# Two of 25 gathered columns in the first message-passing layer move from GpSimd's indirect DMA to one-hot matmuls on TensorE

### Which function is being tuned?

```python
h = jnp.maximum(_layernorm(x, axis=-1), 0.0)
# layer 0 (_L0_gnn_ref(h, edge_index, edge_attr_64, ...))
e_proj = edge_attr @ Wl + bl
msg = jax.nn.relu(x[src] + e_proj)
agg = jax.ops.segment_sum(msg, dst, num_segments=x.shape[0])
return (x + agg) @ Wn + bn
# layer 1: two GAT convolutions over the same src, dst with 4 heads of 16
alpha = jax.nn.leaky_relu(a_src[src] + a_dst[dst] + a_edge, 0.2)
ex = jnp.exp(alpha - amax[dst])
out = jax.ops.segment_sum(alpha[:, :, None] * h[src], dst, num_segments=n)
```

### What does the change do?

- Layer 0 fetches 23 columns of a group (22 by GpSimd in one group of four) and picks two with TensorE: 14 runs times 3 pieces are 42 matmuls of 448 columns for each picked column. The first pick of the next group stands between parts of this group's projection, the second behind the third part.
- The relu table is split into three bf16 pieces in SBUF ahead of the first group (ScalarE and VectorE in turn, eight parts). They lie in the buffers of the node features, which are loaded again from DRAM at the start of the node stage.
- The projection goes in four parts of 7, 6, 6 and 6 columns instead of two of 13 and 12.
- The numbers of picked nodes come from one plain load of all source numbers instead of a strided load of three per group.
- Four groups build 2, 1, 2 and 1 pairs of histogram matrices instead of 2 each, so that 80 groups do this instead of 60. VectorE makes them first in a group, then takes the picked columns and makes the next one-hots, then scans.
- The attention layers keep their picks; only their semaphore counts go on from layer 0's.

```diff
-QHALF = QUADS // 2
+COUNTS = (2, 1, 2, 1)
+QHALF = (GROUPS - 1) // sum(COUNTS)
+PICKS_0 = 2
+FEW_0 = G - PICKS_0
+CUT_0 = 63
...
+RELU_PARTS = slices((7, 14, 14, 14, 14, 7, 14, 14))[::-1]
...
+    def relu_pieces(self, J):
+
+        n = PIECES * D
+        if J.stop <= CUT_0:
+            v = self.h_nodes[:, :, :].rearrange("p j c -> p (j c)").bitcast(BF16)
+        else:
+            v, J = self.x_nodes[:, :, :].rearrange("p j c -> p (j c)").bitcast(BF16), slice(J.start - CUT_0, J.stop - CUT_0)
+        return v[:, J.start * n:J.stop * n].rearrange("p (j s c) -> p j s c", s=PIECES, c=D)
+
+    def relu_picks(self):
+
+        v = self.x_nodes[:, :, :].rearrange("p j c -> p (j c)")
+        at = (NJ - CUT_0) * PIECES * D // 2
+        n = RUNS * P // 2
+        hots = [v[:, at + c * n:at + (c + 1) * n].bitcast(BF16).rearrange("p (b e) -> p b e", e=P) for c in range(PICKS_0)]
+        at += PICKS_0 * n
+        lane = v[:, at:at + PICKS_0 * P].rearrange("p (c e) -> p c e", e=P)
+        at += PICKS_0 * P
+        return hots, lane, v[:, at:at + RUN * D].rearrange("p (r c) -> p r c", c=D)
...
-    return tiles_in(q, G) + layer * tiles_in(q, FEW)
+    return tiles_in(q, FEW_0) + layer * tiles_in(q, FEW)
...
-    SPLIT = ((0, 13), (13, G))
-    proj = m.psum[:, 0:13 * D]
+    pick_place = m.area(at + 500, GROUPS, PICKS)
+    src_all = ew_all.bitcast(I32)
+    SPLIT = ((0, 7), (7, 13), (13, 19), (19, G))
+    SPLITS = len(SPLIT)
+    proj = m.psum[:, 0:7 * D]
+    ps_rows = m.psum[:, 512:512 + RUN * D].rearrange("p (r c) -> p r c", r=RUN)
     terms = m.psum[:, 1024:1024 + D * W].rearrange("p (c g) -> p c g", c=D)
-    BANK = 8
-
-    READY = 8
-    lanes = m.psum[:, 3072:3072 + LO]
+    ps_lane = m.psum[:, 3072:3072 + PICKS_0 * P].rearrange("p (c e) -> p c e", c=PICKS_0)
+    rests = [m.psum[:, at_rest:at_rest + 14 * D].rearrange("p (j c) -> p j c", c=D) for at_rest in (1024, 2048)]
+    hots, lane, chosen = m.relu_picks()
...
+            sp.wait_ge(ew_free, 1)
+            sp.dma_start(src_all, m.src.rearrange("(p f) -> p f", p=P)).then_inc(picks_in, 16)
...
-                pool.wait_ge(projected, 2 * (4 * i + q) + 2)
+                pool.wait_ge(projected, SPLITS * (4 * i + q + 1))
                 pool.sem_inc(m.turn, 1)
-                for t in range(tiles_of(q, last, G)):
+                for t in range(tiles_of(q, last, FEW_0)):
...
+            def spread_lane(g):
+                pe.wait_ge(m.lane_ready, g + 1)
+                for c in range(PICKS_0):
+                    done = nc.tensor.matmul(ps_lane[:, c, :], lane[:, c, :], m.ident[:, :], start=True, stop=True)
+                done.then_inc(m.spread, 1)
+
+            def pick(g, c, first=0, end=RUNS):
+                if first == 0:
+                    pe.wait_ge(m.hot_ready, PICKS_0 * g + c + 1)
+                    pe.wait_ge(taken, PICKS_0 * g + c + 1)
+                for b in range(first, end):
+                    pieces = m.relu_pieces(slice(b * RUN, (b + 1) * RUN))
+                    for piece in range(PIECES):
+                        done = nc.tensor.matmul(ps_rows, hots[c][:, b, :], pieces[:, :, piece, :],
+                                                start=b == 0 and piece == 0, stop=b == RUNS - 1 and piece == PIECES - 1)
+                if end == RUNS:
+                    done.then_inc(m.picked, 1)
+
+            def project_part(q, g, i, part, last):
+
+                k = q % 2
+                lo, hi = SPLIT[part]
+                if part == 0:
+                    pe.wait_ge(attr_in[k], 16 * (2 * i + q // 2 + 1))
+                pe.wait_ge(relued, SPLITS * g + part + 1)
+                for t in range(lo, hi):
+                    nc.tensor.matmul(proj[:, (t - lo) * D:(t - lo + 1) * D], attr[k][:, t, :], m.w_edge[:, :],
+                                     start=t == lo, stop=False)
+                if part == 0:
+                    pe.wait_ge(gathered[q], 16 * tiles_before(q, i, last, FEW_0))
+                if part == SPLITS - 1:
+                    pe.wait_ge(combined, PICKS_0 * (g + 1))
+                    if alone(q) and not last:
+                        pe.wait_ge(rows_in, 16 * P * (i + 1))
+                nc.tensor.matmul(proj[:, 0:(hi - lo) * D], m.ident[:, :], rows_g[q][:, lo:hi, :].rearrange("p g c -> p (g c)"),
+                                 start=False, stop=True).then_inc(projected, 1)
+
             def project(q, g, i, last=False):
-
-                k = q % 2
-                pe.wait_ge(attr_in[k], 16 * (2 * i + q // 2 + 1))
-                for half, (lo, hi) in enumerate(SPLIT):
-                    pe.wait_ge(relued, 2 * g + half + 1)
-                    for t in range(lo, hi):
-                        nc.tensor.matmul(proj[:, (t - lo) * D:(t - lo + 1) * D], attr[k][:, t, :], m.w_edge[:, :],
-                                         start=(t - lo) % BANK == 0, stop=False)
-                    if half == 0:
-                        pe.wait_ge(gathered[q], 16 * tiles_before(q, i, last, G))
-                        if alone(q) and not last:
-                            pe.wait_ge(rows_in, 16 * P * (i + 1))
-                    for t in range(lo, hi, BANK):
-                        end = min(t + BANK, hi)
-                        last_one = nc.tensor.matmul(proj[:, (t - lo) * D:(end - lo) * D], m.ident[:, :],
-                                                    rows_g[q][:, t:end, :].rearrange("p g c -> p (g c)"),
-                                                    start=False, stop=True)
-                    last_one.then_inc(projected, 1)
+                project_part(q, g, i, 0, last)
+                if not last:
+                    pick(g + 1, 0, 0, RUNS // 2)
+                project_part(q, g, i, 1, last)
+                if not last:
+                    pick(g + 1, 0, RUNS // 2, RUNS)
+                project_part(q, g, i, 2, last)
+                if not last:
+                    spread_lane(g + 2)
+                    pick(g + 1, 1)
+                project_part(q, g, i, 3, last)
...
                 project(q, g, i)
-                for slot in range(2):
-                    count_up(slot, 2 * g + slot + 1)
+                pe.wait_ge(hot, sum(COUNTS) * i + sum(COUNTS[0:q + 1]))
+                for n in range(COUNTS[q]):
+                    nth = sum(COUNTS[0:q]) + n
+                    count_up(nth % 2, sum(COUNTS) * i + nth + 1)
 
             def between():
-                for nth in range(8 * QHALF + 1, GROUPS + 1):
+                for nth in range(sum(COUNTS) * QHALF + 1, GROUPS + 1):
                     count_up((nth - 1) % 2, nth, close=nth == GROUPS)
...
+            pe.wait_ge(m.split, len(RELU_PARTS))
+            spread_lane(0)
+            pick(0, 0)
+            spread_lane(1)
+            pick(0, 1)
             run_halves(pe, first, between, project)
 
         @blk.scalar
         def _(act):
+            def lay_out_keep(g):
+                act.wait_ge(scanned, g + 1)
+                nc.scalar.activation(keeps[:, :, 1:W], along(m.keep[:, bass.ds(g * G, G)], 1, D), ACT.Copy)
+
+            def relu_part(g, part):
...
+                lo, hi = SPLIT[part]
+                if part == 0:
+                    act.wait_ge(terms_free, g + 1)
+                act.wait_ge(projected, READY + SPLITS * g + part + 1)
+                nc.scalar.activation(terms[:, :, 1 + lo:1 + hi],
+                                     proj[:, 0:(hi - lo) * D].rearrange("p (g c) -> p c g", c=D), ACT.Relu).then_inc(relued, 1)
+
             def body(q, g, i, last=False):
                 k = q % 2
-                act.wait_ge(scanned, g + 1)
-                nc.scalar.activation(keeps[:, :, 1:W], along(m.keep[:, bass.ds(g * G, G)], 1, D), ACT.Copy)
-                act.wait_ge(terms_free, g + 1)
-                for half, (lo, hi) in enumerate(SPLIT):
-                    act.wait_ge(projected, READY + 2 * g + half + 1)
-                    nc.scalar.activation(terms[:, :, 1 + lo:1 + hi],
-                                         proj[:, 0:(hi - lo) * D].rearrange("p (g c) -> p c g", c=D), ACT.Relu).then_inc(relued, 1)
+                for part in range(1, SPLITS):
+                    relu_part(g, part)
+                if not last:
+                    relu_part(g + 1, 0)
                 act.wait_ge(scanned, g + 2)
                 act.wait_ge(stored[k], 16 * (2 * i + q // 2 + 1))
                 nc.scalar.activation(rows_out[k], sums[k][:, :, 1:W].rearrange("p c g -> p g c"), ACT.Copy).then_inc(rows_ready, 1)
                 act.wait_ge(rows_ready, g + 1)
                 act.dma_start(out_v[:, bass.ds(g * G, G), :], rows_out[k]).then_inc(stored[k], 16)
+                if not last:
+                    lay_out_keep(g + 1)
...
-            act.dma_start(pick_src, m.src.rearrange("(p g t) -> p g t", p=P, t=G)[:, :, FEW:G]).then_inc(picks_in, 16)
+            for b, J in enumerate(RELU_PARTS):
+                rest = rests[b % 2][:, 0:width(J), :]
+                if b > 1:
```

(138 more changed lines are left out.)

50 lines of the change are left out of this document (18 added, 32 removed).

### What does the profiler show before the change?

One profiled execution on the slowest core, in us unless ns is written; L12 is line 12 of the kernel. 1 busy time (PEld: TensorE's weight loads), 2 busy tenths in 40 slices (PEclk: granted clock), 3 DMA queues, 4 the chain that ended last, 5 costly groups with the idle time before them and its releaser, 6 DMA issues. The chain is left out here.

```text
span 11623.7 us, 186352 instructions
## 1 busy us (share of the span) xinstructions
PE 8914.9 (77%) x44423; PEld 4972.2 (43%) x44423; DVE 6944.8 (60%) x7451; ACT 2550.1 (22%) x2471; POOL 8554.7 (74%) x8978
## 2 busy tenths in 40 slices
PE   3555556445454459999999999946999999999993
PEld 2434444333333334444444444423444444444441
DVE  5554555111111138777877877844778778778784
ACT  1222222222222112222222222211222222222221
POOL 6777777777777667777777777756777777777774
PEclk8666666555555559999999999976999999999996
DMA  5333333333333212222222222211222222222222
GB/s 140 81 81 78 81 81 79 83 78 81 81 78 84 54 39 69 66 69 69 69 69 66 69 69 69 69 50 36 69 69 69 69 66 69 69 69 69 66 69 64
DMA packets 567808, 828.12 MB, mean 71 GB/s; under 512 B 362345, under 2 KB 367052, under 8 KB 557930
## 3 DMA queue, kind: packets, MB, share of 16 engines
q0 software_dynamic: 287008, 311.19, 14.9%
q10 hardware_dynamic: 100796, 342.32, 7.7%
q1 hardware_dynamic: 179118, 167.17, 6.5%
HBM read 462.92 MB, written 361.81 MB: 71 GB/s over the span
## 5 line engine op out<-in xcount | busy, mean ns | idle before, releaser
L1484 POOL DMA_INDIRECT stream<-att_table,idx x4030 | 3815.4, 947 | 1229.7 <-issue 1229.7
L826 POOL DMA_INDIRECT work<-relu_table,idx x3094 | 2932.0, 948 | 952.0 <-issue 943.1
L871 PE MATMUL psum<-work,ident 128*128 128x512 f32 x1000 | 745.0, 900 | 1678.1 <-DMA work<-relu_table,idx 1389.0
L1006 DVE TENSOR_TENSOR_SCAN work<-work,psum 128x1664 f32<-128x1664 f32 x125 | 452.6, 3621 | 2603.6 <-ACT psum L906 2603.6
L1484 POOL DMA_INDIRECT work<-att_table,idx x1346 | 1274.8, 947 | 453.4 <-issue 410.0
L1502 PE MATMUL psum<-h_nodes,dst_hi 128*128 128x476 bf16 x6000 | 1309.8, 374 | 144.2 <-DVE dst_hi L1607 143.9
L1502 PE MATMUL psum<-h_nodes,dst_lo 128*128 128x476 bf16 x6000 | 1259.5, 364 | 0.0
L1502 PE MATMUL psum<-h_nodes,one_hot 128*128 128x476 bf16 x6000 | 1258.4, 364 | 0.0
L863 PE MATMUL psum<-w_edge,stream 65*128 65x64 f32 x6250 | 1075.3, 350 | 179.2 <-ACT psum L906 179.2
L863 PEld LDWEIGHTS psum<-w_edge,stream 65*128 65x128 f32 x6250 | 1035.8, 262 | 340.6 <-ACT psum L906 338.9
L871 PEld LDWEIGHTS psum<-work,ident 128*128 128x128 f32 x1000 | 295.7, 325 | 1954.3 <-DMA work<-relu_table,idx 1272.8
(11 more groups left out here) (270 smaller groups left out, 9540.1 us busy)
## 6 DMA issues: line engine op xcount, KB each, us to landing
edge_rows<-work ACTq DMA_DIRECT2D x250, 900.0 KB
stream<-att_table ACTq DMA_DIRECT2D x7936, 0.3 KB
work<-att_table SPq DMA_DIRECT2D x7936, 0.3 KB
stream<-in_edge_attr SPq DMA_DIRECT2D x125, 800.0 KB
edge_sums<-work ACTq DMA_DIRECT2D x125, 800.0 KB, 3.5
stream<-att_table,idx POOLq DMA_INDIRECT x4030
work<-relu_table SPq DMA_DIRECT2D x3968, 0.2 KB
work<-relu_table,idx POOLq DMA_INDIRECT x3094
```

The source lines that it names most:

```text
L826: pool.indirect_dma_start(rows_g[q][:, t, :], None, m.relu_table, bass.IndirectOffsetOnAxis(m.idx[:, q, t:t + 1], 0)).then_inc(gathered[q] ...
L871: last_one = nc.tensor.matmul(proj[:, (t - lo) * D:(end - lo) * D], m.ident[:, :], rows_g[q][:, t:end, :].rearrange("p g c -> p (g c)"), s ...
L1006: nc.vector.tensor_tensor_scan(sums[k].rearrange("p c g -> p (c g)"), keeps.rearrange("p c g -> p (c g)"), terms.rearrange("p c g -> p (c ...
L1484: pool.indirect_dma_start(rows_g[q][:, t, :], None, m.att_table, bass.IndirectOffsetOnAxis(m.idx[:, q, t:t + 1], 0)).then_inc(gathered[q], 16)
```

### How long did it take before?

| | before |
|---|---|
| time, median of 3 runs | 11613.32 us |
| profiled execution | 11625.47 us |
| its span | 11623.7 us |
| PE busy | 8914.9 us (77%) |
| DVE busy | 6944.8 us (60%) |
| ACT busy | 2550.1 us (22%) |
| POOL busy | 8554.7 us (74%) |
| mean granted TensorE clock | 0.821 |

### Did it help?

Faster: a run takes 1.7% less time than it did.

The changed kernel takes 11411.22 us (median of 4 runs, 11405.2 to 11412.92), the kernel before 11614.78 us beside it. The ratio is 0.9825 (95% interval 0.9811 to 0.984), a gain of about 204 us.

What follows compares the result with a forecast made beforehand. GpSimd's unbroken indirect DMAs, 1.25 us each, were taken to bound layer 0; 312 us leave the path and 25 us are added for a later start and the reload, giving 11,325 us, between 11,285 and 11,440.

Steps and rivals of the forecast that it cites:

- The DMAs, 312 us off the path: Layer 0 on GpSimd: 250 fewer indirect DMAs at 1.25 us each take 312 us off the path that sets the end.
- The other engines have to fit into 28.4 us: Layer 0, per group: TensorE needs 25 us at full clock, VectorE 24 us, so both fit GpSimd's 28.4 us.
- The old work: TensorE in layer 0, without the picks: 17 us a group at clock 0.62, some 9 us at full clock.
- The picks: TensorE in layer 0: 84 matmuls a group at 0.20 us each, full clock, add about 16 us.
- The matrices ahead of the picked columns: VectorE in layer 0, groups with two pairs: matrices may hold up TensorE's second pick for about 2 us.
- The clock: TensorE in layer 0: a granted clock of 0.8 to 1.0, since at half clock it would never pause.
- The way to be slower that the prediction named: Layer 0: pauses keep TensorE's clock near 0.7, a group takes 36 us, time about 12,150 us; slower had chance 0.08.
- A later start and the reload, 25 us together: Layer 0's start and loading the node features again: 25 us added, most of which should hide behind fetches and node-stage gathers.

### Why was the prediction right, and where its sum was off?

The direction and the range were right (11,325 us forecast, between 11,285 and 11,440; 11411.22 us measured), and so was the main cause: GpSimd's indirect DMAs bounded layer 0, one each 1.25 us, and 250 of them went. The gain was 204 us where 288 were forecast. That gap is a step that failed: TensorE was to fit into GpSimd's 28.4 us a group with some 2.4 us to spare, and took 28.98 us.

**The DMAs, 312 us off the path: right.** With nearly all of the picks' matmuls left out, so that TensorE could not hold anything up, the last gather was issued 311 us earlier than in the kernel before (3626.7 instead of 3937.5 us), and the kernel took 11319.8 us. The profile's mean of 947 ns for one such DMA understates its price, since 0.30 us that the profile calls issue follow each; the count in a stretch, 800 in 1000 us, gives 1.25 us. Nor does the 0.94 us hold the transfer: the gather for the fix of the last rows shows 0.94 us and landed after 7.2 us. That agrees with the Trainium skill, "Perfetto Trace Analysis", DMA Instruction — SWDGE (GPSIMD): the end that is shown for such an instruction is that of writing the descriptors, not of moving the data.

**"The other engines have to fit into 28.4 us": this is the step that failed.** The prediction gave TensorE 16 us for the picks, 9 us for its old work, and about 2 us of waiting in the groups with two pairs of histogram matrices, 1 us on average: 26 us. In 1000 to 2000 us GpSimd issued 785 DMAs, which are 34.5 groups of 22.75, so a group took 28.98 us: 27.6 us in which TensorE was busy (952.38 / 34.5) and 1.4 us in which it waited for VectorE to take a picked column (47.6 / 34.5). Counted from the start of one run of matmuls to the start of the next, the 27.6 us are 16.6 us of picks, 8.4 us of projecting and adding rows, 2.1 us of histogram and 0.5 us of spreading the numbers of the picked nodes.

- The old work, 8.4 + 2.1 = 10.5 us, is the term that was mis-sized. The prediction's own row gives it: 552 us busy over 32.3 groups are 17.1 us, and at a clock of 0.62 that is 10.6 us of full clock, not 9.
- The spreading, 0.5 us, was put at nothing.
- The picks would have taken 84 times 0.189 us, 15.9 us, at full clock. They took 16.6 us, because TensorE's clock fell in each wait for a picked column. The sum had them at full clock throughout. (By the prediction's own 0.20 us, 84 of them are 16.8 us.)

The same 27 matmuls without and with such a wait before them, from the timeline of the changed kernel:

```profile
1519.45 5.27 PE L909 MATMUL psum<-h_nodes,x_nodes 128*128 128x448 bf16 x27
...
1548.70 6.73 PE L909 MATMUL psum<-h_nodes,x_nodes 128*128 128x448 bf16 x27 [3.02 <-DVE x_nodes L1144]
```

In the first case the granted clock was 1.00. In the second it was 0.50 from 1548.7 to 1550 us and 1.00 again from 1552 us. So a wait of 3.0 us cost 1.5 us more behind it, and there were 17 waits in 34.5 groups.

The Trainium skill has the time between matmuls at full clock in "TensorE: Matmul & The Clock Gate", Wait — 56ns, not 53.3ns?: columns divided by 2.4 GHz plus about 2.5 ns. For 448 columns this gives an estimate of 189 ns. The trace agrees: 27 of them start within 5.11 us, 0.189 us each.

**What half a microsecond a group did.** The excess itself cost GpSimd some 30 us of waits in the groups. It also took away the slack: GpSimd may fetch ahead by up to four groups, and a stop of TensorE costs nothing as long as some of these four buffers are still free. When TensorE came to the five left-over pairs of histogram matrices, 52 us without a projection, they were full or nearly so, and GpSimd stood still for 51.5 us. Together that is 82.1 us. With four of the five leftovers left out the kernel took 11367.5 us, 43.7 us less. With one pair of matrices less in every four groups, and the same five leftovers, it took 11328.46 us, 82.8 us less, and GpSimd's waits for TensorE fell from 82.1 to 3.1 us. With VectorE making only one column in 25 of each matrix, and all of TensorE's matmuls kept, it took 11328.3 us: TensorE's own work fits, and its waits for VectorE are what tips it over.

So the main cause of the missing gain is shown: TensorE's pace in the groups with a histogram, waits included, 28.98 against 28.4 us, which turned a stop that the buffers would have absorbed into time. The prediction did not look at this stop at all. The kernel before has it too, and there GpSimd never waited for TensorE, which was busy for only half of the time. The change also made the stop longer, 52 us instead of 39 us: VectorE now makes a left-over pair only when TensorE has added the one before, 9.1 us a pair, where it used to work one ahead, 6.0 us a pair.

**The matrices ahead of the picked columns: a wait of 2 us in the groups with two pairs was forecast, 2.8 us were measured (47.6 us in 17 waits).** The order is right all the same: with the picked columns first and the matrices behind them the kernel took 12362.09 us, 951 us more, because the matrices then stand between the last pick and the scan and TensorE waits 11 us a group for them.

**The clock: the forecast was right.** It was forecast between 0.8 and 1.0 in layer 0, since at half clock TensorE would never pause; 0.97 was granted in 1000 to 2000 us, where it had been 0.62. The sum then left out what the missing 0.03 cost, 0.7 us a group in the picks. The way to be slower that the prediction named, a clock of 0.7 and 36 us a group, did not come. (By its own figures it would have meant about 12,210 us, not 12,150: 125 groups of 35.7 instead of 30.9 us.) It was not far fetched: with the picked columns taken ahead of the matrices, TensorE paused 27% of the time and was granted 0.83, and without most of the picks' matmuls it was granted 0.62 again.

**A later start and the reload, 25 us together: about right.** The reload is the second loading of the node features, whose buffers hold the bf16 pieces during layer 0. The start cost nothing (the first gather at 60.9 us, at 62.2 us before). Behind the last gather of layer 0, 19 us were lost. TensorE's last group took 5.7 us longer, in four parts, each with its own wait for the relu. The fix of the last rows, three small GpSimd DMAs that wait for each other, took 6.6 us longer (18.4 instead of 11.8), and the gathers of the node stage took 5.6 us longer. The last two are the reload's: without it the kernel took 11398.31 us, 12.9 us less. The prediction expected most of the reload to hide, and most did: the loads are 6.3 MB. What they cost is the time of small DMAs that share the engines with them, in the one place where a chain of such DMAs is waited for. The gather for the fix landed after 7.2 us beside them, after 2.6 us before. The Trainium skill describes this sharing in "DMA: Bandwidth & Descriptors", Queues, rings and completion order: an engine takes turns between the queues that have work for it, packet by packet. The trace agrees as far as it shows this: GpSimd's small DMA was not kept until the loads were done, which took 11 us for the first of them alone, but was slowed from 2.6 to 7.2 us. No run here shows the order of single packets.

What stays open: what the changed kernel would take if VectorE made a left-over pair while TensorE adds the one before, as it did in the kernel before. The diff moves the pattern that the matrices are compared with from column 3072 of PSUM to column 3840, near the histogram at column 3584, and adds the wait; a kernel with the pattern elsewhere and the old wait was not tried. By the two stops, 52 and 39 us, I estimate some 13 us.

### What carries over to other kernels?

When work is moved off the engine that sets the pace, the new pace of each other engine has to be known to better than the margin that is left, waits included: here 2% too much on TensorE took 82 of 312 us. A wait counts more than its length where the clock falls in it. Look then for every place where the second engine stops for long (a stage between two loops, leftovers of an unrolled count), and for what the change does to that stop. It is free only while buffers are free, and an engine without slack never frees them. Where work can be spread, a load slightly below the pace nearly everywhere beats one that is above it in two thirds of the loop and below it in the rest: five pairs of histogram matrices in four groups took 82.8 us less than six.

### What did the runs show that was not expected?

- A stop of 52 us cost 51.5 us or nothing, depending on whether four groups ahead of it made six pairs of matrices or five (11411.22 and 11328.46 us with the same five leftovers).
- TensorE's clock falls fast when the work has gaps: 1.00 in a stretch just before the leftovers, 0.66 and 0.50 in the first 40 us of them. From 20 and 50 us slices of the changed kernel:

```profile
2440.00:2460.00 20.00, 19.37 (x131) 12.69 (x130) 9.83 (x9) 3.22 (x5) 15.12 (x16) 1.00 0.31 78
2460.00:2480.00 20.00, 3.76 (x33) 3.55 (x34) 16.00 (x7) 0.00 (x0) 15.10 (x16) 0.66 0.30 60
2480.00:2500.00 20.00, 7.61 (x70) 7.18 (x68) 12.21 (x4) 0.00 (x0) 6.60 (x7) 0.50 0.08 14
2500.00:2550.00 50.00, 42.46 (x229) 27.25 (x228) 20.38 (x23) 10.78 (x9) 7.64 (x9) 0.82 0.16 42
```

- A low clock costs nothing where TensorE has room: with 78 of the picks' 84 matmuls a group left out it was granted 0.62 and was busy for 703 us in 1000 us, and the kernel was the fastest of all that ran here, 11319.8 us.
